# Convolutions as 64x64 products of single taps on lines stored once, and quadrant products in the last stage

**Trace summary.** The page is one execution under the profiler, slowest core; times in us unless marked ns, Lnnn a source line. Parts: engine busy times, 40 slices in busy tenths (PEclk is TensorE's granted clock), DMA queues, the critical chain, the costliest instruction groups (busy, mean ns, idle before and its releaser), DMA issues.

```text
span 238.7 us, 6554 instructions; the slowest of 8 cores (234.5 to 238.7 us)
## 1 busy us (share of the span) xinstructions
PE 207.8 (87%) x2626; PEld 130.3 (55%) x2626; DVE 158.5 (66%) x266; ACT 134.8 (56%) x190; POOL 27.9 (12%) x25
## 2 busy tenths in 40 slices
PE   6998798998958887999999979889979989999991
PEld 6764454545535664236542435453369979994430
DVE  2258959998997456573177988956792356896443
ACT  2156559986776675685446430012699999313362
POOL 0000303345000000000000020000810000002032
PEclk9999999999988998899999899999999999999998
DMA  4997414497000000000009950000000991000013
GB/s 73 350 315 251 147 58 159 154 281 253 3 4 0 3 1 0 0 3 5 3 25 335 314 211 0 3 0 0 0 3 10 316 337 50 3 0 0 0 44 132
DMA packets 3772, 22.96 MB, mean 96 GB/s; under 512 B 544, under 2 KB 800, under 8 KB 2080
## 3 DMA queue, kind: packets, MB, share of 16 engines
q1 hardware_dynamic: 3744, 22.56, 29.1%
HBM read 21.51 MB, written 1.05 MB: 94 GB/s over the span
## 4 chain that ended last, share of the span: by engine, by line
PE 49%; DVE 16%; ACT 12%; issue 10%; DMA 8%; POOL 1%; DVEq 1%; ACTq 0%; SPq 0%; POOLq 0%
PE ps L1016 49%; DMA BANDS<-band 5%; DMA WORK<-xall 3%; ACT WORK L375 2%; ACT WORK L478 2%; ACT R L401 2%; DVE WORK L633 1%; DVE st L763 1%; POOL gm L341 1%; ACT R L473 1%; DVE WORK L789 1%; DVE PAIRS L615 1%; DVE CSUM L665 1%; DVE R L940 1%; DVE WORK L923 1%
## 5 line engine op out<-in xcount | busy, mean ns | idle before, releaser
L1016 PE MATMUL ps<-WORK,WT 64*64 64x512 f32 (+1 forms) x256 | 44.3, 623 | 3.6 <-ACT WORK L478 2.0
L478 ACT ACTIVATE WORK<-ps,BC 128x1024 f32<-128x1024 f32 x24 | 26.1, 1113 | 22.7 <-PE ps L1016 22.6
L1016 PE MATMUL ps<-BANDS 128*64 128x128 f32 x576 | 34.6, 279 | 2.7 <-DVE BANDS L929 1.5
L1016 PEld LDWEIGHTS ps<-BANDS 128*64 128x64 f32 x576 | 33.7, 178 | 4.3 <-issue 4.3
L1016 PEld LDWEIGHTS ps<-WORK,WT 64*64 64x64 f32 (+1 forms) x256 | 13.4, 143 | 24.8 <-issue 24.5
L1016 PE MATMUL ps<-WT,KC 128*128 128x256 f32 x88 | 22.7, 406 | 0.0
L633 DVE TENSOR_TENSOR WORK<-WORK,R 128x2048 f32<-128x2048 f32 x8 | 18.3, 2286 | 1.9 <-ACT R L391 1.9
L552 ACT ACTIVATE BANDS<-ps 64x512 f32<-64x512 f32 x32 | 19.2, 600 | 0.3
L1016 PE MATMUL ps<-WORK,P 64*64 64x256 f32 x256 | 17.3, 404 | 2.3 <-ACT R L401 1.2
L1016 PEld LDWEIGHTS ps<-WT,KC 128*128 128x128 f32 x88 | 16.8, 200 | 3.6 <-issue 1.4
L665 DVE TENSOR_REDUCE CSUM<-WORK 128x32 f32<-128x2048 f32 x8 | 18.2, 2276 | 0.0
(11 more groups left out here) (151 smaller groups left out, 303.8 us busy)
## 6 DMA issues: line engine op xcount, KB each, us to landing
WORK<-xall SPq DMA_DIRECT2D x7, 1024.0 KB, 6.9
BANDS<-band SPq DMA_DIRECT2D x1, 3072.0 KB, 19.3
BANDS<-band SPq DMA_DIRECT2D x1, 2560.0 KB, 12.8
BANDS<-band SPq DMA_DIRECT2D x1, 2048.0 KB, 9.8
BANDS<-band SPq DMA_DIRECT2D x1, 1536.0 KB, 11.4
WT<-wmats SPq DMA_DIRECT2D x1, 1344.0 KB, 13.3
WORK<-xall SPq DMA_DIRECT2D x2, 512.0 KB, 7.1
XOWN<-xown SPq DMA_DIRECT2D x1, 1024.0 KB, 10.7
```

Of the source, the lines that this page charges most:

```text
L478: nc.scalar.activation(dst, unit(unit_of(job, s)), ACT.Silu, bias=BC[:, bias:bias + 1]).then_inc(out_of(job, s)[0], 1)
L1016: return nc.tensor.matmul(o, lhsT, rhs, start=start, stop=stop)
```

**Old kernel.**

| what | number |
|---|---|
| time, median of 3 (lowest to highest) | 240.69 us (240.53 to 241.39) |
| the profiled execution's own time; its span | 240.29 us; 238.7 us (cores 234.5 to 238.7 us) |
| granted TensorE clock of the cores | 0.976 to 0.994 |
| busy: PE, PEld, DVE, ACT | 207.8, 130.3, 158.5, 134.8 us |
| TensorE's work ahead of the convolutions ends | 173.7 us |
| second transpose of the context ends (VectorE) | 173.3 us |
| convolutions on TensorE, levels 1 and 2 | 175.24 to 194.31 us |
| convolutions on TensorE, level 3 | 195.43 to 211.07 us, after 1.12 us of idle time for the bands' DMA |
| gate products on VectorE (L940), 128x256 | 0.62 us each |
| sums on VectorE (L954), 128x256 | 0.42 us each |
| GELU writes of padded lines (L552), 64x512 | x32, 19.2 us, 0.60 us each |
| granted clock in 175 to 224 us; in 224 to 239 us | 1.00; 0.92 |

**Computes.**

```python
y = einsum('bhwc,cd->bhwd', gn(x), Wf) + bf
q, ctx, gates = y[..., :C], y[..., C:2*C], y[..., 2*C:]
for l, k in enumerate((k0, k1, k2)):
    ctx = gelu(dwconv_same(ctx, k))
    ctx_all = ctx_all + ctx * gates[..., l:l+1]
ctx_global = gelu(mean(ctx, axis=(1, 2)))
ctx_all = ctx_all + ctx_global * gates[..., 3:]
x_out = q * (einsum('bhwc,cd->bhwd', ctx_all, Wh) + bh)
mu = mean(x_out, -1); var = mean(square(x_out - mu), -1)
x_out = (x_out - mu) * rsqrt(var + LN_EPS) * gamma + beta
x = x + einsum('bhwc,cd->bhwd', x_out, Wp) + bp
```

**Patch.**

- The convolutions use one 64x64 product for each tap, input half and output half. The lines are stored once, in LINEV; the shifted copy is gone, and ScalarE writes GELU straight into LINEV for levels 1 and 2, one activation of 128 partitions for a bank. VectorE transposes the context directly into LINEV.
- For odd banks the two halves change places from input to output, so that four products in turn use four different quadrants of TensorE's array. After levels 1 and 3 the halves of those banks are exchanged, after level 2 they are back, so the gate products of level 2 write across the halves (gated_across, four instructions of 64 partitions in place of two of 128), and the rows of Wh are laid accordingly.
- All bands fit on chip, and the third level's bands are loaded with the others.
- The gates are stored so that the width is contiguous; sums of two slots are one instruction. The third level is handed over in six steps, the last four of them two channels for each bank.
- In the last stage, centring and variance are four products of 64x64 on 256 columns each, into two banks, and the variance overwrites the banks of the centred values. The next centring but one waits until the logarithm has read them. The order of TensorE's work there is changed, and of the nine filling products ahead of it four are left.

```diff
 
-BAND = tuple(P * n for n in PASSES)
-LATE = CQ // 2 * BAND[1] // BAND[2]
-EARLY = CQ - LATE
-BAND_AT = ([CQ * BAND[1] + BAND[0] * c for c in range(CQ)], [BAND[1] * c for c in range(CQ)],
-           [CQ * BAND[1] + BAND[2] * c for c in range(EARLY)] + [BAND[2] * c for c in range(LATE)])
-BANDS2 = (range(EARLY), range(EARLY, CQ))
-LINED_AT = CQ * BAND[1] + EARLY * BAND[2]
+BAND = tuple(C * kk for kk in KERNELS)
+BAND_AT = tuple(CQ * sum(BAND[:l]) for l in range(LEVELS))
+LINED_AT = CQ * sum(BAND)
+
+
...
-        BANDS = sb("BANDS", [P, LINED_AT + 2 * LINED])
+        BANDS = sb("BANDS", [P, LINED_AT + LINED])
...
 
+        def two_banks(n):
+
+            return ps[:, 2 * (n % 2):2 * (n % 2) + 2, 0:HALF // 2]
...
 
         OT = [places(0)[:, HALF * i:HALF * (i + 1)] for i in range(4)]
 
         def bands_of(l, channels):
-            at = BAND_AT[l][channels.start]
+            at = BAND_AT[l] + channels.start * BAND[l]
             return BANDS[:, at:at + len(channels) * BAND[l]]
 
-        def padded(z, on):
-
-            half = 1 - z if on else z
-            v = BANDS[PAIR * half:PAIR * (half + 1), LINED_AT + LINED * z:LINED_AT + LINED * (z + 1)]
-            return v.rearrange("p (s m w) -> p s m w", s=NS, w=WP)[:, :, :, PAD - on:PAD - on + W]
-
-        def pair_lines(v, z):
-            return v[PAIR * z:PAIR * (z + 1), :].rearrange("p (s m w) -> p s m w", s=NS, w=W)
-
-        def bank_of(v, q):
-
-            n = CQ * BH // 4
-            return v[:, :, n * q:n * (q + 1), :]
+        LINEV = BANDS[:, LINED_AT:LINED_AT + LINED].rearrange("p (s m w) -> p s m w", s=NS, w=WP)
+
+        def inner(channels):
+
+            return LINEV[:, :, BH * channels.start:BH * channels.stop, PAD:PAD + W]
+
+        def channels_of(q, lo=0, hi=4):
+            return slice(4 * q + lo, 4 * q + hi)
 
         def lines(v):
             return v.rearrange("p (s c g w) -> p s c g w", s=NS, c=CQ, g=BH)
 
-        def lined(v, q):
-            return lines(v)[:, :, 4 * q:4 * (q + 1)]
+        def lined(v, channels):
+            return lines(v)[:, :, channels]
 
         def gates_of(l, s):
-            v = GATES.rearrange("p (w u s g l) -> p u s l g w", w=W, s=NS, g=BH, l=4)[:, 0, s, l, :, :]
-            return v.rearrange("p (o g) w -> p o g w", o=1).to_broadcast([P, 4, BH, W])
+            v = GATES.rearrange("p (u s g l w) -> p u s l g w", w=W, s=NS, g=BH, l=4)[:, 0, s, l, :, :]
+            return v.rearrange("p (o g) w -> p o g w", o=1)
+
+        def spread_gates(l, s, channels):
+            return gates_of(l, s).to_broadcast([P, channels.stop - channels.start, BH, W])
 
...
             sp.wait_ge(sem("ein_mm"), NS)
             load_bands(0, range(CQ), "band0_loaded")
             load_bands(1, range(CQ), "band1_loaded")
-
-            for n, done in enumerate((("conv_mm0", 4), ("conv_mm1", 2))):
-                sp.wait_ge(sem(done[0]), done[1])
-                load_bands(2, BANDS2[n], f"band2_loaded{n}")
+            load_bands(2, range(CQ), "band2_loaded")
...
 
-            pool.wait_ge(sem("conv_out2"), 4)
+            pool.wait_ge(sem("conv_out2"), len(STEPS))
             pool.wait_ge(sem("z0_summed"), 1)
-            product, total = lined(Z1, 3)[:, 1], lined(Z, 3)[:, 1]
-            nc.gpsimd.tensor_tensor(product, lined(CT[2], 3)[:, 1], gates_of(2, 1), ALU.mult).then_inc(sem("last_gated"), 1)
+            last = channels_of(*STEPS[-1])
+            product, total = lined(Z1, last)[:, 1], lined(Z, last)[:, 1]
+            nc.gpsimd.tensor_tensor(product, lined(CT2, last)[:, 1], spread_gates(2, 1, last), ALU.mult
+                                    ).then_inc(sem("last_gated"), 1)
             pool.wait_ge(sem("last_gated"), 1)
             nc.gpsimd.tensor_tensor(total, total, product, ALU.add).then_inc(sem("z_summed"), 1)
...
@@ -527,38 +519,30 @@
             contexts(0)
             queries(0)
             contexts(1)
+            act.wait_ge(sem("gate_mm"), 1)
+            nc.scalar.activation(GROW, unit(2), ACT.Identity, bias=BC[:, GB:GB + 1]).then_inc(sem("grow_ready"), 1)
             queries(1)
 
-
-            act.wait_ge(sem("bands_zeroed"), 2)
-            act.wait_ge(sem("lin_ready"), NS)
-            for q in range(4):
-                for z in range(2):
-                    ins = nc.scalar.activation(bank_of(padded(z, 1), q), bank_of(pair_lines(LIN, z), q), ACT.Copy)
-                ins.then_inc(sem("padded"), 1)
-                if q == 1:
-                    act.wait_ge(sem("gate_mm"), 1)
-                    nc.scalar.activation(GROW, unit(2), ACT.Identity, bias=BC[:, GB:GB + 1]).then_inc(sem("grow_ready"), 1)
-
             def gelu(l, q):
 
-                act.wait_ge(sem(f"conv_mm{l}"), q + 1)
-                if l == 1 and q == 0:
-                    act.wait_ge(sem("conv_mm0"), 4)
-                bank = ps[:, 4 * (l % 2) + q, :]
-                if l + 1 < LEVELS:
-                    for z in range(2):
-                        for on in range(2):
-                            ins = nc.scalar.activation(bank_of(padded(z, on), q), bank[PAIR * z:PAIR * (z + 1), :].rearrange(
-                                "p (s m w) -> p s m w", s=NS, w=W), ACT.Gelu)
-                    ins.then_inc(sem("padded"), 1)
-                nc.scalar.activation(lines(CT[l])[:, :, 4 * q:4 * (q + 1)].rearrange("p s c g w -> p s (c g w)"),
-                                     bank.rearrange("p (s n) -> p s n", s=NS), ACT.Gelu
-                                     ).then_inc(sem(f"conv_out{l}"), 1)
-
-            for l in range(LEVELS):
+                act.wait_ge(sem(f"conv_mm{l}"), q // 2 + 1)
+                if l == 1:
+                    act.wait_ge(sem("gated0"), q + 1)
+                nc.scalar.activation(inner(channels_of(q)), ps[:, 4 * l + q, :].rearrange("p (s m w) -> p s m w", s=NS, w=W),
+                                     ACT.Gelu).then_inc(sem(f"conv_out{l}"), 1)
+
+            def last_gelu(n):
+                q, lo, hi = STEPS[n]
+                act.wait_ge(sem("conv_mm2"), n // 2 + 1)
+                nc.scalar.activation(lined(CT2, channels_of(q, lo, hi)).rearrange("p s c g w -> p s (c g w)"),
+                                     ps[:, q + 2 * (lo // 2), :].rearrange("p (s c n) -> p s c n", s=NS, c=4)[:, :, lo:hi].rearrange(
+                                         "p s c n -> p s (c n)"), ACT.Gelu).then_inc(sem("conv_out2"), 1)
+
+            for l in range(LEVELS - 1):
                 for q in range(4):
                     gelu(l, q)
+            for n in range(len(STEPS)):
+                last_gelu(n)
             act.wait_ge(sem("gsum_ready"), 1)
             nc.scalar.activation(gcol[:, NS:2 * NS], gcol[:, 0:NS], ACT.Gelu, scale=1.0 / TOK).then_inc(sem("glob_ready"), 1)
...
             def centred_squares(n):
                 act.wait_ge(sem("cen_mm"), n + 1)
-                nc.scalar.activation(CSQ[n], ps[:, n % 2, :], ACT.Square).then_inc(sem("csq_ready"), 1)
+                nc.scalar.activation(CSQ[n].rearrange("p (a n) -> p a n", a=2), two_banks(n), ACT.Square
+                                     ).then_inc(sem("csq_ready"), 1)
...
                 act.wait_ge(sem("var_mm"), n + 1)
                 act.wait_ge(sem("eps_set"), 1)
-                nc.scalar.activation(RS[n], ps[:, 2 + n % 2, :], ACT.Ln, bias=eps[:, 0:1]).then_inc(sem("lnv_ready"), 1)
+                nc.scalar.activation(RS[n].rearrange("p (a n) -> p a n", a=2), two_banks(n), ACT.Ln, bias=eps[:, 0:1]
+                                     ).then_inc(sem("lnv_ready"), 1)
                 act.wait_ge(sem("lnv_ready"), n + 1)
                 nc.scalar.activation(RS[n], RS[n], ACT.Exp, scale=-0.5).then_inc(sem("rs_ready"), 1)
...
@@ -918,59 +904,72 @@
             norm(2, 1, G4(1))
 
 
+            dve.wait_ge(sem("bands_zeroed"), 1)
             for s in range(NS):
                 dve.wait_ge(sem("ctx_out"), 2 * s + 2)
-                nc.vector.transpose(LIN[:, LINE * s:LINE * (s + 1)].rearrange("p (m w) -> p w m", w=W),
+                nc.vector.transpose(LINEV[:, s].rearrange("p m w -> p w m")[:, PAD:PAD + W, :],
                                     CTXC(s).rearrange("p (h w) -> p w h", h=H)).then_inc(sem("lin_ready"), 1)
-            dve.wait_ge(sem("bands_zeroed"), 2)
-            dve.wait_ge(sem("lin_ready"), NS)
+            dve.wait_ge(sem("grow_ready"), 1)
+
+            grow = GROW.rearrange("p (h w) -> p w h", h=H)
+            link(nc.vector.transpose(GATES.rearrange("p (m w) -> p w m", w=W), grow))
+
+            def gated(l, channels, to, slots=range(NS)):
+
+                for s in slots:
+                    v = lined(CT2, channels)[:, s] if l == 2 else inner(channels)[:, s].rearrange(
+                        "p (c g) w -> p c g w", g=BH)
+                    ins = TT(lined(to, channels)[:, s], v, spread_gates(l, s, channels), ALU.mult)
+                return ins
+
+            def gated_across(channels, to):
+
+                for s in range(NS):
```

(221 more changed lines are left out.)

**After the run.** Run time went down by 4.9%.

The changed kernel takes 229.06 us (median of 4 runs, 228.45 to 229.71) against 240.69 us for the kernel before (4 runs, 240.53 to 241.39): a ratio of 0.9512 with a 95% interval of 0.9476 to 0.9548, faster by 11.6 us. The time lies in the range of 228.5 to 236.5 us, near its lower end; 232.2 us was forecast.

What follows compares the result with a forecast made beforehand. The prediction took TensorE to bound the kernel in the convolutions. From 240.7 us it took 7 us before the tail and 1.5 us in the tail, giving 232.2 us, range 228.5 to 236.5.

Steps and rivals of the forecast that it cites:

- TensorE is the limit where the change acts: In the convolutions: their 576 instructions keep TensorE busy for 34.6 us, 60 ns apiece, and this bounds the stretch.
- The sum: Whole kernel: 240.7 us less 7 us before the tail and 1.5 us in the tail gives 232.2 us.
- 27 to 34 ns, about 31: Convolutions: time for each of 960 64x64 instructions on four quadrants, 30 us in all, 4.6 us less than before.
- the 68 ns: Pace of existing 256-column products, 17.3 us for 256 instead of the ideal 54 ns, used to set the convolution pace.
- The earlier start, 1.5 us: Before the first convolution: removing the padded copies, which hold it to 175.24 us, gives 1.5 us.
- The bands' wait of 1.1 us, taken as gain: Third level of the convolutions: its bands are loaded early, so its 1.1 us wait goes.
- VectorE trails by no more than 3.5 us: End of the convolutions: contiguous gates bring products nearer 0.42 than 0.62 us; VectorE ends at most 3.5 us after TensorE.
- The last stage, 1.5 us: Tail: quadrant products take 0.43 us against 0.85, some 3 us of work; shared banks give back about half.
- The way to the other side, weight loads at 41 ns or more: Convolutions: 64x64 weight loads set the pace, 960 take 39 us, kernel about 242 us; chance of slower 0.05.

**Why the prediction was right, and where its steps failed.**

**The main cause.** The kernel before was held in the convolutions by ScalarE and then VectorE, with TensorE close behind; the change relieved all three. The relief of TensorE alone brought nothing in the time and that of ScalarE alone 0.3 us; VectorE's alone was not run in the kernel before. From the first convolution to the last sum of lines it went from 39.20 to 30.05 us, 9.15 of the 11.7 us gained.

- *TensorE alone brings nothing.* With 128 of the 576 instructions of the convolutions left out of the kernel before, so that TensorE had 27.3 us of work instead of 34.6, the kernel took 242.1 us, ratio 1.0039, and the last sum of lines ended 39.06 us after the first product instead of 39.20.
- *ScalarE alone brings next to nothing.* With three GELU writes instead of five for each bank in the kernel before it took 240.4 us: in the execution with a trace, cores without a wait for the bands gained 3 us, and the slowest lost it to bands that came up to 2.6 us late and to the clock that fell with the wait.
- *Together, with all bands loaded early, they bring it.* With the four extra GELU activations put back into the changed kernel it took 236.2 us. Beside it the kernel before took 240.4 us, so 4.2 us of the gain stand without ScalarE's relief, and the other 7 us or so of the 11.6 need it. About 1 us of these 7 is the clock, which fell to 0.50 for a while on six of the eight cores after TensorE had waited: the last sum of lines came 6.5 us later than in the changed kernel in the median, and 5.3 to 5.5 us later on the two cores whose clock stayed full. With two quadrants used instead of four it took 256.0 us, so the 27 us between that and 229.1 hang on four products side by side. The two reliefs together, without early bands and contiguous gates, were not run.
- *One condition more:* of the nine filling products of TensorE behind the convolutions five were taken out. With ScalarE relieved in the kernel before and all nine kept, the way from the last sum to the product with GMASK (the first one that needs the global context) took 3.67 us instead of 2.34, which took back 1.3 of the 4.2 us gained in front of it; in the changed kernel it takes 2.11.

**"TensorE is the limit where the change acts": this step failed.** It was read from the busy group of the convolutions (34.6 us of a stretch of 36) and from the chain, which names TensorE. ScalarE stood without a gap for 23.7 us in the same stretch, and VectorE for the 11 us after it. What gives it away is in the trace of before: TensorE's stream took 34.6 us on one core and 35.8 on another, and the last sum of lines ended 39.2 us after its start on both. The forecast held because the same change cut ScalarE's five writes for a bank to one, and made VectorE's products cheaper. The sum priced no term for ScalarE and named no such condition, so that part of the right number is luck.

**The pace, "27 to 34 ns, about 31": right in kind, 2.5 ns too slow.** It was 28.5 ns on the slowest core (27.4 us of busy time / 960) and 28.0 ns on the quickest stream (26.84 us); the stream took 27.5 us where 29.8 had been forecast. The guess took in the 68 ns of the 256-column products (17.3 us for 256). At full clock 32 of them took 1.96 us in the kernel before, 61 ns each with the group's end in it, and one group, at a granted clock of 0.60, took 3.14 us, so the 68 ns was no pace at full clock. The gain in all was 11.6 us instead of 8.5: the mis-sized pace is 2.3 us of that (29.8 - 27.5), a trail behind TensorE of 2.5 us instead of 3.5 is about 1 us, and the last stage took 0.7 us back.

**The earlier start, 1.5 us: right,** 1.56 us measured. TensorE's own earlier work is what holds the first product now, and no longer the copies.

**The bands' wait of 1.1 us, taken as gain: wrong by itself.** On the slowest core of the kernel before the wait was there and cost next to nothing, since the last sum ended 39.24 us after the first product where cores without the wait have 39.16 to 39.20. It would have cost once ScalarE was quicker, as the kernel before with three GELU writes for a bank shows, so loading the bands early was a condition and not a term.

**VectorE trails by no more than 3.5 us: right,** 2.48 us on the median core. A gate product went from 0.62 to 0.42 us; with the gates read with a stride again the last sum came 0.8 us later and the kernel took 231.7 us. What the smaller last steps bring was not run alone.

**The last stage, 1.5 us: half of it, 0.79 us.** TensorE was busy 12.56 of 12.65 us there, from the first centring to its last product, and is busy 10.77 of 12.03 us now. Two things took back the 3.4 us that quadrant products save. TensorE changes between 128x128 and 64x64 products 10 times; with the projections as 64x64 products too (3 changes) the stage took 13.57 us instead of 14.29. And the fourth centring waits 0.39 us for ScalarE's logarithm in the shared banks, the second one 0.87 us for VectorE. With the last stage put back as before the kernel took 228.8 us, which the times can't tell from 229.1, while the stage itself measured 15.08 us.

**The way to the other side, weight loads at 41 ns or more: ruled out.** It was drawn from a group that also waited for other things. In the changed kernel 960 weight loads fill 26.8 us, 28 ns each, and with half the columns for each product they ran at 15 ns.

**What to carry to other kernels.**

Before pricing less work on the busiest engine, look for another that runs without gaps in the same stretch, and compare the cores: a wait that one core has and another hasn't, with the same end on both, shows that the engine with the wait isn't the limit. Where engines are that close, a change that relieves one of them measures as nothing, so relieve them together and move late loads out of the way in the same step. Filling products that were sized for an old wait have to be sized anew when the wait shrinks (1.3 us). More and smaller products pay when successive ones fall on different quadrants of the array (27.5 us against 53.5 us on two), and neighbours should keep one shape (0.72 us for seven changes).

**What the runs showed of the hardware that wasn't expected.**

- With half the columns, TensorE stopped for up to 2.0 us after each 256 instructions (128 products and their weight loads), one such block for every 3.3 to 4.4 us, with no semaphore or DMA of data behind it. The trace has what it waited for, in the queue that the page lists as instructions (packets, MB, share; 16 KiB a packet):

```profile
q8 instruction: 24, 0.39, 0.8%
```

  In the stream with half the columns each core has seven stops and seven packets of this queue, 3.2 to 4.4 us apart and 0.9 to 1.5 us long, and each of the 56 stops ends 1.2 to 1.6 us after the end of such a packet. So TensorE waits there for its instructions. The Trainium skill, page "Runtime: NRT & Kernel Launch", section "Instruction fetch mechanics", has instructions refilled in blocks of 16 KiB, 256 instructions, and the trace agrees with both figures. It also calls the fetch hidden; here, at 15 ns for a product, the stops are in plain sight, and the measurement decides.
- The changed kernel is near this limit too: a block takes 3.58 us on its quickest core (26.84 us x 128 / 960). On core 2, whose stream took 28.24 us, two short stops show, 1.44 and 1.54 us after the end of a packet:

```profile
194.52 3.78 PE L1016 MATMUL ps<-BANDS 64*64 64x128 f32 x128 [0.21 <-issue]
```

  I read the rest of the spread of the streams, 26.84 to 28.24 us, the same way; that is not shown.
- Instructions of 64x64 on 64 columns start 15 to 16 ns apart when four quadrants are in use (2.10 us for 128), the weight loads beside them. The Trainium skill, page "TensorE: Matmul & The Clock Gate", section "Wait — 56ns, not 53.3ns?", gives a floor of 25 ns from start to start; with four quadrants the trace is below it, and the measurement decides.
- Short idle time of TensorE ahead of the last stage can cost more than itself: with fewer products in the kernel before, the granted clock was 0.50 over 215 to 220 us on core 0, after TensorE had been busy 4.07 of 7 us, and the way from GMASK's product to the first centring took 5.14 us in the median instead of 4.03.
